# Second attention of a perceiver kernel: chunked search, sums from 32 scores, a chunked last head

### What is the reference?

```python
scores = q @ k.T * 32 ** -0.5              # 4 heads, 256 x 4096 each, masked
topv, topi = jax.lax.top_k(scores, 32)     # every other score gets no weight
attn = softmax(scores where >= topv[..., -1:], else -inf)
out = (mean over the 4 heads of attn) @ context
```

### What does the change do?

A second small tile `top_e` takes the exponentials of the 32 largest scores, and the sum is a reduction over these (`share`) instead of an accumulation in the 4096-wide masking. The search of the second pass waits for its scores chunk by chunk. `weigh_top(6)` moves into the last search, behind 24 of its 32 maxima. The seventh pass is scaled and added half by VectorE (front) and half by ScalarE and GpSimd (back). The exponential, the mask and the weighted addition of the last pass go in chunks of 512.

```diff
--- before.py
+++ after.py
@@ -224,6 +224,7 @@
 
         AMT = wqkv[:, :, 0:4 * P].rearrange("p n (u t) -> p n u t", u=4)
         m8 = sb("m8", [P, 2, 32], F32, big)
+        top_e = sb("top_e", [P, 2, 32], F32, big)
         big.close()
         moe = ExitStack()
         Gh = sb("Gh", [P, 8, T], F32, moe)
@@ -247,6 +248,7 @@
         moe.close()
 
         bank = lambda b: PS[:, b, :]
+        DVE_COLS, BACK = slice(0, M), slice(M // 2, M)
 
         at = lambda *tags: {tag: n + 1 for n, tag in enumerate(tags)}
         LN = at("ln0", "ln1", "ln2", "ln3", "xin", "ln4", "nout", "ln5", "ln6")
@@ -1063,13 +1065,15 @@
             for n in range(8):
                 t, h = divmod(n, 4)
                 act.wait_ge(S("top_found"), n + 1)
-                nc.scalar.activation(EB[:, n % 2, :], Asc[:, n % 3, :], ACT.Exp, bias=small[:, 64 + n % 2:65 + n % 2])\
-                    .then_inc(S("E_ready"), 1)
+                nc.scalar.activation(top_e[:, n % 2, :], m8[:, n % 2, :], ACT.Exp, bias=small[:, 64 + n % 2:65 + n % 2])\
+                    .then_inc(S("top_exp"), 1)
+                for part in [slice(0, M)] if n < 7 else [slice(g * 512, (g + 1) * 512) for g in range(8)]:
+                    nc.scalar.activation(EB[:, n % 2, part], Asc[:, n % 3, part], ACT.Exp,
+                                         bias=small[:, 64 + n % 2:65 + n % 2]).then_inc(S("E_ready"), 1)
                 if n + 2 < 8:
                     keep_scores(n + 2)
-                if n >= 6:
+                if n == 7:
                     continue
-                act.wait_ge(S("r_ready"), n + 1)
                 act.wait_ge(S("r_ready"), n + 1)
                 if h == 0:
 
@@ -1079,7 +1083,8 @@
                     nc.scalar.activation(AM[:, :], EB[:, n % 2, :], ACT.Copy, scale=small[:, 66 + n % 2:67 + n % 2])\
                         .then_inc(S("E_scaled"), 1)
                 else:
-                    nc.scalar.activation(EB[:, n % 2, :], EB[:, n % 2, :], ACT.Copy, scale=small[:, 66 + n % 2:67 + n % 2])\
+                    part = BACK if n == 6 else slice(0, M)
+                    nc.scalar.activation(EB[:, n % 2, part], EB[:, n % 2, part], ACT.Copy, scale=small[:, 66 + n % 2:67 + n % 2])\
                         .then_inc(S("E_scaled"), 1)
             for g in range(8):
                 keep_turned(act, 1, g)
@@ -1238,11 +1243,12 @@
                     .then_inc(S("absmax_all"), 1)
                 pool.wait_ge(S("absmax_all"), n + 1)
 
-            for n in range(6):
+            for n in range(7):
                 t, h = divmod(n, 4)
                 pool.wait_ge(S("E_scaled"), n + 1)
+                part = BACK if n == 6 else slice(0, M)
                 if h > 0:
-                    nc.gpsimd.tensor_tensor(AM[:, :], AM[:, :], EB[:, n % 2, :], ALU.add).then_inc(S("E_added"), 1)
+                    nc.gpsimd.tensor_tensor(AM[:, part], AM[:, part], EB[:, n % 2, part], ALU.add).then_inc(S("E_added"), 1)
                     pool.wait_ge(S("E_added"), 3 * t + h)
                 if h == 3:
                     nc.gpsimd.sem_inc(S("AM_ready"), 1)
@@ -1567,10 +1573,12 @@
 
                 a, k8 = Asc[:, n % 3, :], m8[:, n % 2, :]
                 for c in range(M // PART):
-                    if n == 0 and c % (512 // PART) == 0:
-                        dve.wait_ge(S("A_copied"), c * PART // 512 + 1)
+                    if n < 2 and c % (512 // PART) == 0:
+                        dve.wait_ge(S("A_copied"), CH * n + c * PART // 512 + 1)
                     elif c == 0:
                         dve.wait_ge(S("A_copied"), CH * (n + 1))
+                    if n == 7 and c == 24:
+                        weigh_top(6)
                     last = nc.vector.max(cand[:, 8 * c:8 * c + 8], a[:, PART * c:PART * (c + 1)])
                 link(last)
                 for rnd in range(TOP // 8):
@@ -1611,29 +1619,50 @@
 
             def weigh_top(n):
 
+                s = n % 2
+                dve.wait_ge(S("E_ready"), n + 1)
+                link(stt(EB[:, s, DVE_COLS], Asc[:, n % 3, DVE_COLS], m8[:, s, TOP - 1:TOP], EB[:, s, DVE_COLS],
+                         ALU.is_ge, ALU.mult))
+                nc.vector.sem_inc(S("top_weighed"), 1)
+                share(n)
+
+            def share(n):
+
                 t, s = n // 4, n % 2
-                dve.wait_ge(S("E_ready"), n + 1)
-                link(stt(EB[:, s, :], Asc[:, n % 3, :], m8[:, s, TOP - 1:TOP], EB[:, s, :], ALU.is_ge, ALU.mult,
-                         accum_out=small[:, 68 + s:69 + s]))
-                nc.vector.sem_inc(S("top_weighed"), 1)
+                dve.wait_ge(S("top_exp"), n + 1)
+                link(nc.vector.tensor_reduce(small[:, 68 + s:69 + s], top_e[:, s, :], AX, ALU.add))
                 link(nc.vector.reciprocal(small[:, 68 + s:69 + s], small[:, 68 + s:69 + s]))
                 ts(small[:, 66 + s:67 + s], small[:, 68 + s:69 + s], 0.25, tmask[:, t:t + 1], ALU.mult, ALU.mult)\
                     .then_inc(S("r_ready"), 1)
 
             for n in range(8):
                 find(n)
-                if n >= 1:
+                if 1 <= n < 7:
                     weigh_top(n - 1)
                 settle(n)
 
             dve.wait_ge(S("r_ready"), 7)
             dve.wait_ge(S("E_added"), 4)
-            link(stt(AM[:, :], EB[:, 0, :], small[:, 66:67], AM[:, :], ALU.mult, ALU.add))
-            weigh_top(7)
+            front = slice(0, BACK.start)
+            link(stt(AM[:, front], EB[:, 0, front], small[:, 66:67], AM[:, front], ALU.mult, ALU.add))
+            share(7)
             dve.wait_ge(S("r_ready"), 8)
+            groups = [slice(g * 512, (g + 1) * 512) for g in range(8)]
+
+            def weigh_last(g):
+                dve.wait_ge(S("E_ready"), 8 + g)
+                stt(EB[:, 1, groups[g]], Asc[:, 1, groups[g]], m8[:, 1, TOP - 1:TOP], EB[:, 1, groups[g]],
+                    ALU.is_ge, ALU.mult).then_inc(S("last_weighed"), 1)
+
+            weigh_last(0)
             for g in range(8):
-                ks = slice(g * 512, (g + 1) * 512)
-                stt(AM[:, ks], EB[:, 1, ks], small[:, 67:68], AM[:, ks], ALU.mult, ALU.add).then_inc(S("AM_ready"), 1)
+                if g + 1 < 8:
+                    weigh_last(g + 1)
+                dve.wait_ge(S("last_weighed"), g + 1)
+                if groups[g].start == BACK.start:
+                    dve.wait_ge(S("E_added"), 5)
+                stt(AM[:, groups[g]], EB[:, 1, groups[g]], small[:, 67:68], AM[:, groups[g]], ALU.mult, ALU.add)\
+                    .then_inc(S("AM_ready"), 1)
 
 
             dve.wait_ge(S("film_in"), 16 * 18)
```

### What does the profiler show before the change?

How to read it: one execution, slowest core, us unless ns; L and a number is a source line. 1 busy time by engine, 2 the same in 40 slices (tenths; PEclk the granted TensorE clock), 3 DMA queues, 4 the chain that set the end, 5 groups by cost and what they waited for, 6 DMA issues and landing times.

```text
span 805.0 us, 10463 instructions
## 1 busy us (share of the span) xinstructions
PE 598.2 (74%) x3609; PEld 415.2 (52%) x3614; DVE 522.4 (65%) x1003; ACT 367.1 (46%) x627; POOL 227.8 (28%) x165
## 2 busy tenths in 40 slices
PE   3968899999998995694424695755904947479997
PEld 1447666666665662382312332323604636369997
DVE  1674378887777752389734479999588261356776
ACT  2412366666555664022212475665633203256664
POOL 3000000699800000250810000444040000059996
PEclk9989899999999998697655698887965989569999
DMA  7979106547465321703240000000000594000000
GB/s 191 153 86 139 18 12 77 66 57 89 58 79 67 94 77 41 256 15 99 82 139 18 1 0 0 1 1 0 1 0 0 195 421 193 0 2 1 2 1 15
DMA packets 33571, 55.25 MB, mean 69 GB/s; under 512 B 13128, under 2 KB 28232, under 8 KB 31312
## 3 DMA queue, kind: packets, MB, share of 16 engines
q1 hardware_dynamic: 33456, 54.56, 31.0%
q10 hardware_dynamic: 64, 0.03, 0.0%
HBM read 38.55 MB, written 1.31 MB: 50 GB/s over the span
## 4 chain that ended last, share of the span: by engine, by line
DVE 28%; PE 16%; issue 5%; ACT 4%; POOL 3%; DVEq 0%; ACTq 0%; POOLq 0%
DVE y L1574 5%; DVE EB L1616 4%; POOL prod L1228 3%; PE PS L808 3%; PE PS L819 2%; DVE euc L1738 2%; DVE h_part L1722 2%; DVE hw L1739 2%; ACT h_part L996 2%; PE PS L905 1%; DVE euc L1737 1%; PE PS L676 1%; DVE m L1578 1%; DVE zT L1580 1%; PE PS L865 1%
## 5 line engine op out<-in xcount | busy, mean ns | idle before, releaser
L1363 DVE TENSOR_REDUCE mxp<-PS 128x1 f32<-128x1024 f32 x128 | 151.2, 1219 | 45.8 <-PE PS L570 45.3
L987 ACT ACTIVATE prob<-PS 128x512 f32<-128x512 f32 x256 | 139.0, 595 | 78.2 <-PE PS L578 77.6
L578 PE MATMUL PS<-qst,kst 128*128 128x256 f32 x512 | 92.6, 301 | 10.9 <-DMA qst<-rows 8.0
L578 PEld LDWEIGHTS PS<-qst,kst 128*128 128x128 f32 x512 | 74.7, 189 | 47.6 <-ACT prob L987 30.8
L570 PE MATMUL PS<-kst,qst 128*128 128x512 f32 x256 | 76.8, 418 | 9.4 <-DVE k_lo L1306 7.2
L1245 POOL TENSOR_TENSOR AM<-AM,EB 128x4096 f32<-128x4096 f32 x4 | 35.4, 8854 | 126.2 <-ACT EB L1082 126.2
L595 PE MATMUL PS<-prob,vst 128*17 128x256 f32 x1024 | 68.1, 384 | 0.9 <-ACT prob L987 0.9
L905 PE MATMUL PS<-z_part,gu_part 128*128 128x256 f32 x432 | 63.0, 299 | 5.6 <-POOL gu_part L1255 5.6
L905 PEld LDWEIGHTS PS<-z_part,gu_part 128*128 128x128 f32 x432 | 57.3, 202 | 6.5 <-issue 6.0
L1574 DVE MAX8 y<-Asc 128x8 f32<-128x128 f32 x256 | 50.9, 276 | 8.4 <-ACT Asc L1057 8.4
L570 PEld LDWEIGHTS PS<-kst,qst 128*128 128x128 f32 x256 | 43.8, 192 | 21.0 <-issue 11.1
(11 more groups left out here) (334 smaller groups left out, 1091.1 us busy)
## 6 DMA issues: line engine op xcount, KB each, us to landing
kst<-k_hi SPq DMA_DIRECT2D x32, 256.0 KB, 6.6
gup<-in_gupT_dram SPq DMA_DIRECT2D x4, 2048.0 KB, 24.0
kst<-k_lo SPq DMA_DIRECT2D x16, 256.0 KB, 8.4
down<-in_downT_dram SPq DMA_DIRECT2D x4, 1024.0 KB, 26.0
ctxn<-in_ctx_dram SPq DMA_DIRECT2D x1, 3072.0 KB, 12.0
ctxT<-in_ctxT_dram SPq DMA_DIRECT2D x4, 512.0 KB, 5.7
opart<-ostage SPq DMA_DIRECT2D x128, 16.0 KB, 2.1
ctxT<-in_ctxT_dram SPq DMA_DIRECT2D x1, 2048.0 KB, 11.8
```

Of the source, the lines that this page charges most:

```text
L578: last = nc.tensor.matmul(bank(4 + j % 2)[:, u * T:(u + 1) * T], kst[:, h // 2 % STACKS, (2 * j + u) * P:(2 * j + u + 1) * P], qst[:, h % ...
L987: nc.scalar.activation(prob[:, i % BUFS, :], bank(4 + i % 2), ACT.Exp, scale=HD ** -0.5)\
L1363: nc.vector.reduce_max(mxp[:, n, s:s + 1], PS[:, 2 * (s % 2):2 * (s % 2) + 2, :].rearrange("p a b -> p (a b)"), AX).then_inc(S("s_free"), 1)
```

### How fast was the old version?

| what | value |
|---|---|
| time, median of 3 runs | 809.29 us (808.7 to 809.77) |
| the profiled execution: its own time / its span | 807.04 us / 805.0 us |
| busy: TensorE, VectorE, ScalarE, GpSimd | 598.2, 522.4, 367.1, 227.8 us |
| 453 to 632 us of the span (the second attention): TensorE, VectorE, ScalarE, GpSimd busy | 113.88, 143.67, 99.18, 35.42 us of 179 |
| 584 to 613 us: the same | 0.26, 26.66, 11.48, 8.85 us of 29 |

### What was expected?

The prediction took the second attention as one chain of VectorE work, fed by ScalarE and GpSimd. Its terms summed to 809.3 + 1.0 + 0.2 + 1.5 = 812.0 us; it said 811.8, range 808.0 to 813.6.

### Did it help?

Run time stayed within half a per cent, up by 0.29%.

| kernel | median | runs | ratio to before (95% interval) |
|---|---|---|---|
| before | 808.66 us (806.75 to 810.87) | 20 | |
| changed | 811.0 us (808.29 to 816.13) | 20 | 1.0029 (1.0016 to 1.0043) |

The changed kernel is slower by 2.3 us. The profiled execution of it took 812.71 us with a span of 810.9, that of the kernel before 807.04 with 805.0. These two differ by 5.7 us, more than the medians do, so the spans alone must not be read; the second attention is cut out of both traces at marks that both have. A is the start of the first settling of a maximum (VectorE reads the total of the counts), B that of the sixth, C that of the seventh, D the moment when ScalarE copies the first transposed chunk of the second tile out of PSUM, E the copy of the finished context product.

A forecast was written before the change was run, and what follows sets the result against it.

The forecast's parts named there:

- The search of the second head chunk by chunk: Start of the second head's search, right behind the first head's settling: finer waits for its scores give about 0.
- The sums from 32 scores: VectorE's chain: masking stays 4.49 us, a 32-wide reduction is added behind it; 0.2 us a head, +1.0 for five heads.
- One small exponential on ScalarE's path: ScalarE's path in the second attention: one added small exponential costs +0.2 us.
- The moved masking waits for its exponential and then for GpSimd: Last search: seventh head's masking waits for its exponential (592.0), then GpSimd's addition (597.17), ending at 601.4.
- GpSimd's half addition holds the count of the last search: End of last search: GpSimd adds until 608.8, count ends at 609.1, maximum is settled at 610.4 instead of 603.6.
- From the settled maximum to the first finished chunk: Tail, last head: half addition, scale, masks and 512-wide addition finish the first chunk at 615.4 against 613.9, +1.5 us.
- TensorE's pace behind it stays: Behind the first finished chunk of the last head: TensorE's pace is unchanged, with no term in the sum.
- The strongest way to a faster time: Last search: GpSimd does not hold the 4096-wide masking; seventh head done 4.8 us earlier, about 807.1; chance of faster 0.17.

### Why was the prediction right?

The kernel became 2.3 us slower (808.66 to 811.0 us, ratio 1.0029 with an interval of 1.0016 to 1.0043); a change of +2.5 us, from 809.3 to 811.8, had been forecast (the sum of its terms was 812.0; no reason is given for the 0.2 us less). The main cause is that the masking of the seventh head was moved into the last search, to a place where GpSimd's 8.8 us addition of the sixth head is still running. The masking reads two tensors, waits for that addition to end, and holds up the rest of the search on VectorE. It took 9.41 instead of 4.49 us. With the masking alone put back behind the search the kernel took 806.99 us, and the stretch from the seventh settling of a maximum to ScalarE's copy of the first transposed chunk, called the tail here, fell from 32.62 to 29.34 us (30.92 in the kernel before). Between the first settling and the finished context product the parts are +0.90, +0.20, +1.70 and -0.42 us, where +1.0, +0.2, +1.5 and 0 had been forecast. The mechanism and its sizes were right; that the sum came so close is partly chance, as the last part offsets the excess of the third and each kernel has one trace.

Point by point:

- *The search of the second head chunk by chunk gives about 0.* So it was: the search starts 1.27 us behind the settling of the first head in both kernels. It stands behind that settling in VectorE's program, and in the kernel before the last of its scores was copied at 472.65 us, 0.86 us before it started.
- *The sums from 32 scores cost 0.2 us a head, 1.0 us for five heads.* The stretch of these heads, from the first settling to the sixth, grew from 87.39 to 88.29 us, by 0.90; with the sums alone put back into the masking it was 87.23. The masking is not shortened by losing its accumulation (4.48 to 4.49 us without, 4.49 with it), and one reduction of 0.19 us is added.
- *One small exponential on ScalarE's path costs 0.2 us.* The next stretch, to the seventh settling, grew from 24.58 to 24.78 us, at the same granted clock of 1.00, and was 24.78 us again with the masking put back.
- *The moved masking waits for its exponential and then for GpSimd, and ends 4.2 us behind it.* It waited 2.12 us for the exponential and ended 4.28 us behind GpSimd. When GpSimd added only half of the columns, the masking took 5.10 us, again ending 4.28 us behind, and the stretch fell by 4.30 us.
- *GpSimd's half addition holds the count of the last search.* The count was issued at 610.00 us and ended 0.28 us behind GpSimd; it took 1.95 us, where without GpSimd beside it the same count takes 0.48 us. So the maximum was settled 6.94 us later in its stretch, with 6.8 forecast; 4.92 us of this is the masking's wait behind GpSimd and 2.12 us its wait for the exponential.
- *From the settled maximum to the first finished chunk it is 5.0 instead of 10.3 us, so that the tail loses 1.5 us.* It took 5.24 instead of 10.40 us, and TensorE's transposes began 1.70 us later in the tail. With the chunks alone added to the kernel before, that kernel took 805.11 us (ratio 0.995) and its tail fell by 3.09 us: the gain of the chunks is real. VectorE's half addition gave about 2.1 us more (2.35 instead of 4.49), which is read from lengths and not from a run of its own. The two together, 5.2 us, are less than the 6.9 us lost ahead of them.
- *TensorE's pace behind it stays.* Nearly: from the first copied chunk to the finished product it took 15.55 instead of 15.97 us, at a granted clock of 0.89 instead of 0.85. This term of 0.4 us was put at nothing in the sum; it offsets the tail's 0.2 us of excess.

The strongest way to a faster time had been that the 4096-wide masking is not held by GpSimd. It is: 4.9 of its 9.4 us are that wait.

The halves are no free gain either. With the masking put back behind the search, GpSimd's half addition comes later and holds the first mask of the last head, so that from the settled maximum to the first finished chunk it takes 8.71 us with the halves and 7.38 us with the chunks alone. The chunks alone, at 805.11 us, gave the lowest median of the kernels measured.

The Trainium skill, on the page "SBUF — State Buffer", section "Who interferes with whom", says that a VectorE instruction with two SBUF inputs contends with a GpSimd instruction that reads SBUF, and that whichever is issued first holds the port they share for its whole length while the other waits. The traces agree in both directions: the masking of 4.49 us took 9.41 when issued 3.70 us behind the addition, and with the masking put back GpSimd's half addition of 4.50 us took 5.57 when issued 1.16 us behind VectorE's. The same section says that a VectorE instruction with one SBUF input, outside the modes that use both ports, does not contend with GpSimd. The trace agrees for the maxima of the search, which kept their 0.43 us beside GpSimd's addition; the replacements kept their 0.41 us too.

What stays open: two single traces differ by more than the effect. Six kernels were traced: the one before, the changed one, and those with the masking put back, with GpSimd's addition halved, with the sums put back, and with the chunks alone. Stretches that the edits touch by 0.2 us at most, or not at all, moved between them: from the sixth to the seventh settling 24.6 to 27.5 us (at granted clocks of 1.00 down to 0.89), and from the finished context product to the end of the kernel 173.6 to 175.7 us (0.88 and 0.86). What sets the clock there was not tried. The longer ends, 175.4 to 175.7 us, came in three of the four kernels with the sums from 32 scores or the moved masking, and not in the one with GpSimd's addition halved (174.1), which has both; whether the change has a part in them stays open.

### What carries over to other kernels?

Before an operation with two tensor inputs is moved ahead on VectorE, look at what GpSimd runs at that place: here the operation waited until GpSimd's instruction had ended, and everything behind it on VectorE waited too, even maxima that had run beside GpSimd unhindered in the kernel before. Handing half of an operation to GpSimd had the same price here where VectorE's next operation had two inputs. When one change has several parts, price each by the stretch it acts in; here a part worth 3.1 us was hidden under another that cost more. And compare stretches between marks that both traces have, as the two whole spans can differ by more than the change.

### What was not expected of the hardware?

Removing the accumulation from the 4096-wide masking does not shorten it (4.49 us with it, 4.48 to 4.49 without, where GpSimd does not hold it); only the readout of 0.08 us behind it goes. A wait behind the other engine's instruction is shown as busy time, not as idle time, on both engines: 9.41 us of a VectorE masking and 5.57 us of a GpSimd addition, of which 4.9 and 1.1 us are wait.
